# Reordering the last attention slots and folding a half-filled gate/up product in a layernorm, attention and feed-forward kernel

**Trace summary.** One profiled execution on the slowest core, in us unless ns is written; L12 is line 12 of the kernel. 1 busy time (PEld: TensorE's weight loads), 2 busy tenths in 40 slices (PEclk: granted clock), 3 DMA queues, 4 the chain that ended last, 5 costly groups with the idle time before them and its releaser, 6 DMA issues.

```text
span 2225.6 us, 42900 instructions
## 1 busy us (share of the span) xinstructions
PE 2131.2 (96%) x14336; PEld 1938.7 (87%) x14336; DVE 1883.0 (85%) x4646; ACT 1710.9 (77%) x3655; POOL 1668.8 (75%) x1849
## 2 busy tenths in 40 slices
PE   5999999999999999999999999999999999989998
PEld 4888988888998999988898999988988999978887
DVE  6998989887998989988898999989998899975643
ACT  3888888887888888887888888878888888874332
POOL 3887878887888888877887888878887888862222
PEclk8999999999999999999999999999999999989999
DMA  5332323323322222224222222224222222111000
GB/s 169 108 96 89 93 89 94 101 69 90 101 74 79 79 74 74 77 72 120 60 73 74 70 75 79 79 69 131 77 76 53 70 75 77 37 55 48 20 20 29
DMA packets 76810, 172.16 MB, mean 77 GB/s; under 512 B 11440, under 2 KB 28208, under 8 KB 72496
## 3 DMA queue, kind: packets, MB, share of 16 engines
q1 hardware_dynamic: 76592, 169.43, 26.3%
HBM read 78.16 MB, written 24.12 MB: 46 GB/s over the span
## 4 chain that ended last, share of the span: by engine, by line
PE 70%; DVE 13%; ACT 5%; issue 4%; POOL 4%; DMA 3%; SPq 0%; DVEq 0%; POOLq 0%; ACTq 0%
PE zp L536 22%; PE sc L536 20%; PE mb L536 17%; PE tp L596 7%; DVE e_sb L1106 4%; PE tp L536 3%; DVE raw L1075 3%; DMA swp<-raw 2%; DVE part L1077 2%; POOL swp L1323 1%; DVE acc L1129 1%; ACT zt L788 1%; POOL e_sb L1335 1%; DVE wt L962 1%; ACT sg L811 1%
## 5 line engine op out<-in xcount | busy, mean ns | idle before, releaser
L1335 POOL TENSOR_TENSOR e_sb<-e_sb,sg 128x128 f32<-128x128 f32 (+7 forms) x512 | 693.2, 1354 | 177.2 <-ACT e_sb L817 177.0
L536 PE MATMUL sc<-qk 128*128 128x256 f32 (+2 forms) x2304 | 543.2, 362 | 15.4 <-DVE neg_max L1112 7.3
L536 PE MATMUL zp<-wt,v_sb 128*128 128x256 f32 x3840 | 506.1, 284 | 11.1 <-DVE acc L1129 11.1
L536 PEld LDWEIGHTS zp<-wt,v_sb 128*128 128x128 f32 x3840 | 488.5, 192 | 26.3 <-issue 14.2
L536 PEld LDWEIGHTS sc<-qk 128*128 128x128 f32 x2304 | 374.3, 190 | 58.6 <-DVE neg_max L1112 11.7
L817 ACT ACTIVATE e_sb<-e_sb,neg_max 128x128 f32<-128x128 f32 (+7 forms) x512 | 397.9, 777 | 33.9 <-DVE neg_max L1112 33.7
L962 DVE TENSOR_TENSOR wt<-tp,wt 128x512 fp32r<-128x512 f32 (+3 forms) x768 | 397.7, 546 | 24.8 <-ACT wt L788 18.9
L788 ACT ACTIVATE wt<-tp 128x512 fp32r<-128x512 f32 (+3 forms) x768 | 348.1, 490 | 71.0 <-PE tp L596 67.5
L536 PE MATMUL mb<-xt,wqkv 128*128 128x512 f32 x1512 | 395.2, 397 | 3.6 <-DVE part L1077 3.6
L1106 DVE CUSTOM_DVE_ANT_0 e_sb<-sc,sg 128x128 f32<-128x128 f32 (+7 forms) x512 | 383.2, 748 | 17.8 <-POOL sg L1316 17.1
L1323 POOL TENSOR_TENSOR swp<-swp,part 128x512 f32<-128x512 f32 x256 | 355.1, 1387 | 43.8 <-DVE part L1077 25.7
(11 more groups left out here) (88 smaller groups left out, 2702.8 us busy)
## 6 DMA issues: line engine op xcount, KB each, us to landing
swp<-raw SPq DMA_DIRECT2D x512, 128.0 KB, 2.3
wqkv<-wqkv_kept SPq DMA_DIRECT2D x24, 1536.0 KB, 6.9
wqkv_kept<-wqkv SPq DMA_DIRECT2D x8, 1536.0 KB, 5.1
wo<-wo_kept SPq DMA_DIRECT2D x24, 512.0 KB, 3.3
w_stage<-w_attn SPq DMA_DIRECT2D x32, 256.0 KB, 3.1
bias_sb<-biases SPq DMA_DIRECT2D x32, 130.0 KB, 2.3
xn<-x SPq DMA_DIRECT2D x4, 1024.0 KB, 6.5
wo_kept<-wo SPq DMA_DIRECT2D x8, 512.0 KB, 6.5
```

The lines of the kernel that those rows point to most:

```text
L536: last = nc.tensor.matmul(dst, stat[a], mov[c], start=start and n == 0, stop=stop and n == 2, skip_group_check=not check)
L1335: nc.gpsimd.tensor_tensor(e, e, sg_tile(tile), ALU.mult).then_inc(w_ready, 1)
```

**Old kernel.**

| what | value |
|---|---|
| median of 3 runs | 2224.19 us (2223.16 to 2229.44) |
| the profiled execution | 2227.45 us, span 2225.6 us |
| PE busy | 2131.2 us, 96% |
| DVE, ACT, POOL busy | 85%, 77%, 75% |
| chain that ended last | PE 70%, DVE 13%, ACT 5%, issue 4%, POOL 4%, DMA 3% |

**Reference program.**

```python
def _qlinear(x, wq, scale):
    W = (wq.astype(jnp.float32) - ZERO_POINT) * scale[:, None]
    return jnp.einsum('bsd,hd->bsh', x, W)
...
scores = jnp.einsum('bqhd,bkhd->bhqk', q, k) / ATTN_SCALE
causal = jnp.tril(jnp.ones((S, S), dtype=bool))
scores = jnp.where(causal[None, None], scores, jnp.zeros((), dtype=scores.dtype))
max_v = jnp.max(jnp.abs(scores), axis=-1, keepdims=True)
sgn = jnp.sign(scores)
attn_w = sgn * jnp.exp(sgn * scores - max_v)
attn = attn_w / (jnp.sum(jnp.abs(attn_w), axis=-1, keepdims=True) + 1e-06)
z = jnp.einsum('bkhd,bhqk->bqhd', v, attn)
out = jnp.einsum('bqhd,hdm->bqm', z, W_O) + b_O
...
gate = jax.nn.silu(_qlinear(x, wq_gate, s_gate))
up = _qlinear(x, wq_up, s_up)
return _qlinear(gate * up, wq_down, s_down)
...
x = x + _L0_attn_ref(_layernorm(x), ...)
x = x + _L0_ffn_ref(_layernorm(x), ...)
```

**Modification.** In the turn slots the transposes of the norm are issued right behind the scores of their slot. For the last batch, norm transposes 2 and 3 move to slots 30 and 32, their scaling to slots 27 and 29. The gate and up weights are loaded from slot 23 on, into the rope tables and `raw`, and split in slots 24 to 28. The three early `gate_up` units move from slots 31, 33 and 36 to 30, 31 and 32. Unit 5 of each half makes one product: 64 gate columns and 64 up columns stand side by side as its 128 stationary columns. `dn_ready` counts twice per half, and the last output goes out in two transfers.

```diff
-FW_LOAD_SLOT = SLOTS - 6
-FW_SPLIT_SLOTS = [FW_LOAD_SLOT + 1 + n for n in range(GU_CHUNKS)] + [SLOTS + 1, SLOTS + 2]
-TURN_NORM, LAST_NORM = {22: 0, 23: 1, 24: 2, 25: 3}, {22: 0, 23: 1, 26: 2, 28: 3}
+GU_LOAD_SLOT, DN_LOAD_SLOT = 23, SLOTS - 6
+FW_HIGH_SLOTS = [24, 25, 26, 27, SLOTS + 1, SLOTS + 2]
+FW_LOW_SLOTS = [25, 26, 27, 28, SLOTS + 1, SLOTS + 2]
+TURN_NORM, LAST_NORM = {22: 0, 23: 1, 24: 2, 25: 3}, {22: 0, 23: 1, 30: 2, 32: 3}
-LAST_SCALE = {24: (0, 1), 25: (2, 3)}
+LAST_SCALE = {27: (0, 1), 29: (2, 3)}
-EARLY_GU = {SLOTS - 1: 0, SLOTS + 1: 1, SLOTS + 4: 2}
-EARLY_SILU = {SLOTS + 1: 0, SLOTS + 3: 1}
-EARLY_HIDDEN = {SLOTS + 2: 0, SLOTS + 4: 1}
+EARLY_GU = {SLOTS - 2: 0, SLOTS - 1: 1, SLOTS: 2}
+EARLY_SILU = {SLOTS - 1: 0, SLOTS: 1}
+EARLY_HIDDEN = {SLOTS: 0, SLOTS + 1: 1}
...
+        def hid_rows(u):
+            return slice(P * (u % HT) - HT_AT[u % HT], P)
+        def gate_up_at(u):
+            if u % HT == HT - 1:
+                return sc[0:P // 2, u % 2, 0:512], sc[P // 2:P, u % 2, 0:512]
+            return sc[:, u % 2, 0:512], sc[:, u % 2, 512:1024]
...  (slot of the tensor engine)
                     scores(s + 2, it, turn)
+                norms = LAST_NORM if last else TURN_NORM
+                if turn is not None and s in norms:
+                    turn_transposes(turn, norms[s], xs if last else xn, last)
...
                     project_qk(it * ITER_PJ + n, head // 2 % 2, head % 2, c)
-                norms = LAST_NORM if last else TURN_NORM
-                if turn is not None and s in norms:
-                    turn_transposes(turn, norms[s], xs if last else xn, last)
...  (gate_up)
-                for m in range(2):
+                if h == HT - 1:
                     for k in range(KD):
-                        last = product(sc[:, u % 2, 512 * m:512 * (m + 1)],
-                                       [gu_hl[q][:, k, m, HT_AT[h]:HT_AT[h] + P] for q in range(2)],
+                        last = product(sc[:, u % 2, 0:512], [gu_hl[q][:, k, 2 * HID - P:2 * HID] for q in range(2)],
                                        [xt[:, q, k, HALF * c:HALF * (c + 1)] for q in range(2)], k == 0, k == KD - 1)
+                else:
+                    for m in range(2):
+                        for k in range(KD):
+                            last = product(...)
...  (down)
-                if h == HT - 1:
-                    last.then_inc(dn_ready, 1)
+                    if h == HT - 1 and t % 2:
+                        last.then_inc(dn_ready, 1)
...  (sync, last output)
+                parts = 2 if h == HALVES - 1 else 1
+                for j in range(parts):
+                    sp.wait_ge(y_done, 2 * h + 2 // parts * (j + 1) + Y_RING)
+                    at = slice(4 // parts * j, 4 // parts * (j + 1))
+                    sp.dma_start(rows[:, at, :], res[h][:, at, :]).then_inc(y_out, 16)
```

More of the change, by code:

```diff
@@ L200, in build @@
         qk_flat = qk[:, :, :, :, :].rearrange("p a b c n -> p a (b c n)")
-        gu_hl = [x_[:, 0, 0:GU_W].rearrange("p (k m n) -> p k m n", k=KD, m=2) for x_ in (v_flat, qk_flat)]
+        gu_hl = [x_[:, 0, 0:GU_W].rearrange("p (k n) -> p k n", k=KD) for x_ in (v_flat, qk_flat)]
         h_hl = [x_[:, 1, 0:HT * HALF].rearrange("p (h n) -> p h n", h=HT) for x_ in (qk_flat, v_flat)]
         dn_hl = [wt[:, 0, q, 1:1 + HT, :] for q in range(2)]
-        raw_flat, swp_flat = [x_[:, :, :].rearrange("p a n -> p (a n)") for x_ in (raw, swp)]
         part_flat = part[:, :, :].rearrange("p a n -> p (a n)")
-        fw_stage = [swp_flat[:, 0:HID], swp_flat[:, HID:2 * HID], raw_flat[:, 0:HID], raw_flat[:, HID:2 * HID],
-                    part_flat[:, 0:DN_W // 2], part_flat[:, DN_W // 2:DN_W]]
+        raw_flat = raw[:, :, :].rearrange("p a n -> p (a n)")
+        fw_stage = [cos_t[:, 0:HID], sin_t[:, 0:HID], raw_flat[:, 0:HID], raw_flat[:, HID:2 * HID]]
+        fw_stage += [part_flat[:, 0:DN_W // 2], part_flat[:, DN_W // 2:DN_W]]
         xs = w_stage[:, :, :].rearrange("p a n -> p (a n)").rearrange("p (t d) -> p t d", d=DM)
@@ L212, in build @@
         res = [rows_at[h % 5] for h in range(HALVES - 2)] + [acc[:, 4 * c:4 * c + 4, :] for c in range(2)]
-        fw = [(w_gu[:, HID * j:HID * (j + 1)], [gu_hl[q][:, j // 2, j % 2, :] for q in range(2)]) for j in range(2 * KD)]
+        fw = [(w_gu[:, HID * j:HID * (j + 1)], [gu_hl[q][:, j // 2, HID * (j % 2):HID * (j % 2 + 1)] for q in range(2)]) for j in range(2 * KD)]
         half_dn = DN_W // 2
@@ L503, in _ @@
                     swap(it * ITER_PJ + pj[0], pj[2])
-                if s == FW_LOAD_SLOT:
+                if s in (GU_LOAD_SLOT, GU_LOAD_SLOT + 1):
+                    half = s - GU_LOAD_SLOT
+                    if half == 0:
+                        sp.wait_ge(raw_ready, it * ITER_PJ + ITER_PJ)
+                    else:
+                        for c in range(4):
+                            sp.wait_ge(swap_in[c], 32 * BATCH * HEADS)
+                    for n in (2 * half, 2 * half + 1):
+                        sp.dma_start(fw_stage[n].bitcast(I32), fw[n][0]).then_inc(fw_in[n], 16)
+                if s == DN_LOAD_SLOT:
                     sp.wait_ge(qk_lo, it * ITER_PJ + ITER_PJ + RAW_RING)
-                    for n in range(len(fw)):
-                        src = fw[n][0]
-                        sp.dma_start(fw_stage[n][:, 0:src.shape[1]].bitcast(I32), src).then_inc(fw_in[n], 16)
+                    for n in range(GU_CHUNKS, len(fw)):
+                        sp.dma_start(fw_stage[n].bitcast(I32), fw[n][0]).then_inc(fw_in[n], 16)
             for p in range(4):
@@ L518, in _ @@
                     load_res(5)
[L519 to L522, removed]
+                rows = out[h // 2, HALF * (h % 2):HALF * (h % 2 + 1), :].rearrange("(t p) d -> p t d", p=P)
+                parts = 2 if h == HALVES - 1 else 1
[3 more added lines that the diff above has]
+                    sp.dma_start(rows[:, at, :], res[h][:, at, :]).then_inc(y_out, 16)
+            sp.wait_ge(y_out, 16 * (HALVES + 1))
             sp.wait_ge(x_in, 16 * BATCH)
@@ L698, in gate_up @@
                 pe.wait_ge(h_ready, u + 1)
-                for m in range(2):
+                if h == HT - 1:
                     for k in range(KD):
-                        last = product(sc[:, u % 2, 512 * m:512 * (m + 1)],
-                                       [gu_hl[q][:, k, m, HT_AT[h]:HT_AT[h] + P] for q in range(2)],
+                        last = product(sc[:, u % 2, 0:512], [gu_hl[q][:, k, 2 * HID - P:2 * HID] for q in range(2)],
                                        [xt[:, q, k, HALF * c:HALF * (c + 1)] for q in range(2)], k == 0, k == KD - 1)
+                else:
+                    for m in range(2):
+                        for k in range(KD):
+                            last = product(sc[:, u % 2, 512 * m:512 * (m + 1)],
+                                           [gu_hl[q][:, k, P * ((HT - 1) * m + h):P * ((HT - 1) * m + h + 1)] for q in range(2)],
+                                           [xt[:, q, k, HALF * c:HALF * (c + 1)] for q in range(2)], k == 0, k == KD - 1)
                 last.then_inc(gu_ready, 1)
@@ L928, in silu @@
                 act.wait_ge(h_ready, u + 1)
-                nc.scalar.activation(raw[:, u % 2, :], sc[:, u % 2, 0:512], ACT.Silu,
-                                     scale=sgu_sb[:, 0, u % HT:u % HT + 1]).then_inc(silu_ready, 1)
+                gate = gate_up_at(u)[0]
+                nc.scalar.activation(raw[hid_rows(u), u % 2, :], gate, ACT.Silu,
+                                     scale=sgu_sb[0:gate.shape[0], 0, u % HT:u % HT + 1]).then_inc(silu_ready, 1)
             body(0, True)
@@ L940, in _ @@
                 slot(s, BATCH * ITERS - 1, True, False, BATCH)
-                for n, at in enumerate(FW_SPLIT_SLOTS):
+                for n, at in enumerate(FW_HIGH_SLOTS):
                     if s == at:
+                        if n == 0:
+                            act.wait_ge(z_ready, (BATCH * ITERS - 1) * ITER_PAIRS + 8)
                         ffn_weights_high(n)
@@ L1254, in hidden @@
                 dve.wait_ge(h_lo, u + 1)
-                nc.vector.scalar_tensor_tensor(swp[:, u % 2, :], sc[:, u % 2, 512:1024], sgu_sb[:, 1, u % HT:u % HT + 1],
-                                               raw[:, u % 2, :], ALU.mult, ALU.mult).then_inc(h_ready, 1)
+                rows = hid_rows(u)
+                nc.vector.scalar_tensor_tensor(swp[rows, u % 2, :], gate_up_at(u)[1], sgu_sb[rows, 1, u % HT:u % HT + 1],
+                                               raw[rows, u % 2, :], ALU.mult, ALU.mult).then_inc(h_ready, 1)
             def output(h):
-                dve.wait_ge(dn_ready, h + 1)
                 for j in range(2):
                     n = 2 * h + j
+                    dve.wait_ge(dn_ready, n + 1)
                     dve.wait_ge(y_done, n + 1)
@@ L1279, in _ @@
                 slot(s, BATCH * ITERS - 1, BATCH - 1, True, False, BATCH)
-                for n, at in enumerate(FW_SPLIT_SLOTS):
```

(14 more changed lines are left out.)

**Forecast.** The prediction took TensorE to bound the kernel, most plainly in the feed-forward stretch. Its terms summed as 2224 - 11 (fold) - 6 (passage) - 1 (transposes) - 1 (end) + 1 (late `down`) = 2206 us, range 2198 to 2214 us.

**Outcome.** Faster: a run takes 1.1% less time than it did.

The changed kernel takes 2199.99 us (median of 4 runs, 2198.45 to 2204.25) against 2225.35 us for the kernel before beside it (2223.16 to 2229.44): a ratio of 0.9887, 95% interval 0.9866 to 0.9907, or 25.4 us less. The range of 2198 to 2214 us holds it, 2 us above its lower end; the likeliest value, 2206 us, was 6 us too high. The profiled execution has a span of 2197.9 us.

What follows compares the result with a forecast made beforehand.

Steps and rivals of the forecast that it cites:

- The fold: Feed-forward stretch: unit 5 of each of 8 halves drops from twelve matmuls to six, taking off 8 x 1.37 = 11 us.
- The norm transposes: Turns between batches: issuing these transposes earlier in their slots is worth perhaps 1 us over the other turns.
- the passage: Attention to feed-forward: about 8 us of TensorE idleness and 5 us of slow clock, half of these 13 us, 6 us, gained.
- The late `down`: Feed-forward stretch: ScalarE and GpSimd may come a tenth or two late for one `down` per half, giving back up to 1 us.
- the doubt that the scaling would only move its wait: Attention to feed-forward: the second scaling, leaving slots 24 and 25, may only move its wait; a reason for counting half.
- The loss: End of attention: the three early units are used up by slot 32, so the last output projection waits uncovered; no separate size.
- The end: Last output: it starts on its first half while TensorE makes the second, its transfer is halved; about 1 us of 3.0 goes.
- The way to the other side: Slots 25 to 32: VectorE crowded, new idleness lowers the clock, 15 to 20 us return, 2225 to 2232 us; slower 0.02.
- The sum: Whole kernel: 2224 - 11 - 6 - 1 - 1 + 1 = 2206 us.
- the turns' term: Turns between batches: the perhaps 1 us expected from norm transposes standing earlier in their slots.

**Why the prediction was right, and where it was wrong.**

The change takes off 25.4 us, 2199.99 us for 2225.35. Two parts make up most of it. The fold of the half-filled unit alone takes off 12.5 us (2213.50 us for 2225.98, an interval of 7 to 14 us; 9.7 us by its trace). The norm transposes moved to the front of their slot alone take off 10.1 us (2215.91 us, an interval of 7 to 12 us). The third, the passage to the feed-forward layer, alone takes off 4.7 us (2 to 6). The three measured one by one sum to 27.3 us, without the last output in two. A turn below is the stretch from slot 22 to slot 30 at the end of each of the first three batches, in which the next batch is prepared; `down` is the product that adds a hidden unit into the output.

**The fold: right.** The step was that TensorE is never idle in the feed-forward stretch, that twelve matmuls take 2.74 us, so 8 x 1.37 = 11 us go, less up to 1 us for a `down` that comes late. With the fold alone the stretch from the first `down` to the end took 199.1 us for 208.8, 9.7 us, and the kernel 2213.50 us. The late `down` came too, as it was told: behind each unit 5 its weight load waited 0.28 us for GpSimd's split, and the `down` took 1.54 us for 1.43. Over the 8 halves in the changed kernel, in us in total, times and the longest:

```profile
PEld tp L558 <- POOL v_sb L1416: 2.2, 8, 0.3
```

Silu kept its length, 0.68 us on 64 partitions for 0.69 on 128.

**The norm transposes: right way, wrong size; this is the step that failed.** They were put at about 1 us over the turns. The trace has 8.5 us, 32.5 us for 35.4 from slot 22 to slot 30 in each of three turns, and with the transposes put back into the changed kernel it took 2210.12 us, 10.1 us more. The estimate looked at TensorE alone, where the transposes themselves cost the same at either place. What it missed stands with another engine. ScalarE works in its own order, and its copy of the transpose came before its copy `zt` of the weighed values, which the output projection of the next slot needs. Its waits for norm transposes over the whole kernel, us in total and times, first in the kernel before and then in the changed one:

```profile
  ACT xt L788: 18.8, 14
```

```profile
  ACT xt L814: 2.2, 2
```

Of the 18.8 us, 15.2 lie in the three turns: 0.59, 0.48 and 4.01 us in each. The longest was 4.0 us (5.5 where the clock was low). TensorE paid for it one slot later, with waits of 0.31 us for `zt` and 0.95 us for `part`, in a slot of 4.99 us that takes 3.22 us without. That this is the cause of most of it is shown by the kernel in which TensorE's order stays and ScalarE takes its copy one slot later: 2217.51 us, 8.5 us less, turns of 33.1 us. The remaining 0.6 us of a turn are TensorE's own: the transpose now fills a wait for the accumulation, which is 0.22 us for 0.98. The Trainium skill, "PSUM — Partial Sum Buffer", section "Engine vs sequencer instructions", says that ScalarE's queue is strictly first in, first out; the trace agrees, with the ready `zt` copy standing behind the 4.01 us wait.

**The passage: about right in size, with a half that nothing had shown.** 6 us were counted, half of some 13 us: 8 of idleness and 5 of slow clock. Alone it gained 7.2 us up to the first `down` and lost 1.4 us behind it, 5.8 us in the trace and 4.7 us by the times. The gain was not half of each. From slot 22 of the last batch to the first `down` TensorE was idle for 7.7 us instead of 10.8, and the clock was full where it had been 0.88 on the mean. More than half of it comes from the scaling that leaves slot 25: VectorE did it for 1.94 us in front of the accumulation for which TensorE waited 2.83 us, and the 24 matmuls behind took 5.46 us; without it they were 0.98 and 3.10 us. So the doubt that the scaling would only move its wait did not come true. That the two halves made the counted 6 us is luck. The loss had been named: the early gate and up units are used up, and the last projection waits uncovered. It waited 0.93 us, the first `down` 1.51 us, and the clock of the following stretch was 0.83 on the mean (0.86 in the whole change). The scaling, the weights and the units were not run apart, so the share of the scaling rests on the traces alone.

**The end: right.** About 1 us was expected of the last output in two; from the last matmul to the end it took 5.3 us for 6.7. It had no run of its own, but all five traces with one transfer show 6.7 us and the two with two show 5.2 and 5.3.

**The way to the other side did not come.** VectorE is busy 9.87 of 10 us between 1970 and 1980 us in the changed kernel, so it is indeed crowded, but the granted clock is 1.00 there, and TensorE is idle for only 0.7 us.

**The sum.** It took 18 us off where 25.4 were measured; the two traces are 27.7 us apart. Of the 9.7 us between 18 and 27.7 the turns' term holds 7.5. The fold, the passage and the end together came to 17.8 us for the 17 counted, and 1.3 us lie in stretches that nothing touched. The time still fell inside the range, 2 us above its lower end: that it did so with the turns' term mis-sized by 7.5 us is owed to the width of the range.

**What to carry to other kernels.**

Where engines work through fixed lists per slot, the place of an instruction on the producer is paid by the consumer's list: look for a consumer with a wait of several microseconds and ask what stands in line behind it. A short producer at the end of a slot is worth moving to its front, and where that is not possible the consumer's instruction can be moved back instead, which here gave 8.5 us where the move gave 10.1. A product that uses half of its stationary columns can be joined with its twin; where TensorE never waits that gains nearly its full matmul time, here 1.24 of 1.37 us.

**What was not expected of the hardware.**

The same turn, in code that nothing had altered, takes either 35.4 or 36.9 us. Of the twelve turns in the four traces that kept both engines' old order in the turns, eight took 35.3 or 35.4 us and four 36.8 or 36.9. In the first turn of the fold alone, 24 matmuls took 4.62 us for 3.10, with the granted clock at 0.66 on the mean of 5 us, so for a part of it at the lower of its two levels, 1.2 GHz for 2.4, after waits of 0.81 and 0.98 us close together. With the transposes in front all six turns that were profiled took 32.5 us. The Trainium skill, "TensorE: Matmul & The Clock Gate", Part 1, tells of two levels and a fall of the clock after idleness; this trace agrees, by the 0.66 behind 1.8 us of idleness in 5, but in the kernel before TensorE was idle for the same 1.8 us (busy 3.20 of 5) in the same turn and the clock stayed at 1.00. So the idleness alone does not settle it.

The same row of 24 matmuls in the other traces shows more of this. In the last batch of the four kernels without the new passage it stands behind a wait of 2.57 to 2.95 us, and it took 5.20 to 5.46 us in all four. Behind a wait of 0.98 us, in those twelve turns and in the last batch of the three kernels with the new passage, it took 3.1 us eleven times and 4.6 us four times. Yet it took 3.1 us in all four behind a single wait of 1.74 us at the end of attention. So here too the length of the last wait alone does not settle it.

The short waits of TensorE in attention are therefore worth more than their length in those executions where the clock falls, by 1.5 us a turn here. Of the 16 executions of the kernel before that ran beside the experiments, the five with a mean granted clock of 0.994 or more took 2220.9 to 2223.4 us and the five with 0.991 or less 2227.2 to 2230.0 us. Where in these the clock fell was not traced, nor whether the changed kernel scatters less for this reason.
